# Summing state products by accumulating transposes in an audio tower's state-space scan

**Profile.** How to read it: one execution, slowest core, us unless ns; L and a number is a source line. 1 busy time by engine, 2 the same in 40 slices (tenths; PEclk the granted TensorE clock), 3 DMA queues, 4 the chain that set the end, 5 groups by cost and what they waited for, 6 DMA issues and landing times.

```text
span 2731.6 us, 28053 instructions
## 1 busy us (share of the span) xinstructions
PE 2462.6 (90%) x8396; PEld 1344.6 (49%) x8396; DVE 2217.7 (81%) x2187; ACT 1795.0 (66%) x3275; POOL 1746.1 (64%) x852
## 2 busy tenths in 40 slices
PE   5879899999989999998999999998999989889665
PEld 3435454554645445554544555454545545445233
DVE  4169797987979798897979889797988979798793
ACT  1364775867668586766769676676867677676552
POOL 0067575766858576775757577585857768476682
PEclk7879899998989999998999999899998989899887
DMA  3045253434535343453534354353435435343450
GB/s 127 0 112 131 80 125 88 126 77 124 123 84 122 94 129 77 135 115 88 125 88 127 76 140 110 95 119 99 121 74 135 109 98 124 94 109 77 125 123 15
DMA packets 160425, 282.80 MB, mean 104 GB/s; under 512 B 18113, under 2 KB 159105, under 8 KB 159506
## 3 DMA queue, kind: packets, MB, share of 16 engines
q1 hardware_dynamic: 151426, 271.78, 39.2%
q10 hardware_dynamic: 8848, 9.22, 1.1%
HBM read 271.71 MB, written 9.22 MB: 103 GB/s over the span
## 4 chain that ended last, share of the span: by engine, by line
PE 66%; ACT 12%; DVE 9%; issue 8%; POOL 3%; DVEq 0%; DMA 0%; ACTq 0%; POOLq 0%
PE y_acc L827 26%; PE ring L958 8%; PE ring L948 8%; PE ring L886 4%; DVE decay L1011 4%; PE ring L968 4%; PE ring L866 4%; ACT decay L649 3%; PE ring L840 3%; ACT region_pre L702 2%; PE ring L983 2%; PE ring L896 2%; PE ring L976 2%; ACT region_pre L711 2%; DVE work L1020 2%
## 5 line engine op out<-in xcount | busy, mean ns | idle before, releaser
L561 POOL TENSOR_TENSOR work<-du,b_rows 128x1000 f32<-128x1000 f32 x512 | 1191.6, 2351 | 113.5 <-PE y_acc L827 70.3
L827 PE MATMUL y_acc<-work,ident 128*128 128x500 f32 x2048 | 997.9, 624 | 41.6 <-POOL work L573 22.2
L1011 DVE TENSOR_TENSOR_SCAN decay<-decay,work 128x1000 f32<-128x1000 f32 x384 | 855.2, 2234 | 62.1 <-ACT decay L649 38.8
L649 ACT ACTIVATE decay<-delta,neg_a 128x500 f32<-128x500 f32 x1024 | 648.1, 673 | 277.0 <-DVE work L1020 240.7
L827 PEld LDWEIGHTS y_acc<-work,ident 128*128 128x128 f32 x2048 | 397.4, 202 | 481.5 <-issue 406.7
L573 POOL TENSOR_TENSOR work<-work,c_rows 128x1000 f32<-128x1000 f32 x128 | 295.8, 2311 | 289.7 <-DVE work L1011 289.6
L1020 DVE TENSOR_TENSOR work<-decay,c_rows 128x1000 f32<-128x1000 f32 x384 | 455.9, 1194 | 6.2
L1011 DVE TENSOR_TENSOR_SCAN work<-decay,work 128x1000 f32<-128x1000 f32 x128 | 286.1, 2235 | 34.2 <-ACT decay L649 34.0
L968 PE MATMUL ring<-region_pre,w_in 128*128 128x500 f32 x512 | 239.0, 613 | 31.9 <-ACT gate L754 31.2
L702 ACT ACTIVATE region_pre<-ring,neg_max 125x125 f32<-125x125 f32 x256 | 89.4, 365 | 245.0 <-DVE neg_max L1145 244.9
L948 PE MATMUL ring<-h,w_f 128*128 128x500 f32 x512 | 227.8, 589 | 1.4 <-ACT h L726 0.7
(11 more groups left out here) (147 smaller groups left out, 2834.3 us busy)
## 6 DMA issues: line engine op xcount, KB each, us to landing
b_rows<-bc_scratch SPq DMA_DIRECT2D x512, 250.0 KB, 3.6
c_rows<-bc_scratch SPq DMA_DIRECT2D x512, 250.0 KB, 4.1
out<-h ACTq DMA_DIRECT2D x16, 500.0 KB
region_mlp<-in_f_nat SPq DMA_DIRECT2D x1, 1024.0 KB
work<-in_up SPq DMA_DIRECT2D x1, 1024.0 KB, 9.0
work<-in_down SPq DMA_DIRECT2D x1, 1024.0 KB, 11.0
region_pre<-in_f_t SPq DMA_DIRECT2D x1, 1024.0 KB, 11.9
w_f<-in_f SPq DMA_DIRECT2D x1, 1024.0 KB, 13.1
```

The lines of the kernel that those rows point to most:

```text
L561: nc.gpsimd.tensor_tensor(work[:, f % W_SLOTS], du[:, HT * h:HT * h + HT, :], b_rows[:, f % B_SLOTS].unsqueeze(1).to_broadcast([P, HT, T]) ...
L649: ins_ = nc.scalar.activation(decay[:, f % DA_SLOTS, m * T:(m + 1) * T], delta[:, HT * h + m], ACT.Exp, scale=neg_a[:, HT * h + m, n:n + 1])
L827: ins_ = nc.tensor.matmul(y_acc[m][:, 0:T], ident[:, :], work[:, (past[s_term] + j) % W_SLOTS, m], start=(j % NS == 0), stop=last, skip_gr ...
L1011: nc.vector.tensor_tensor_scan(w if j in POOL_READS else a, a, w, 0.0, ALU.mult, ALU.add).then_inc(s_state, 1)
```

**Starting point.**

| | before |
|---|---|
| median of 3 runs | 2733.8 us (2722.69 to 2739.51) |
| profiled execution, its time | 2733.35 us |
| profiled execution, span | 2731.6 us |
| mean granted TensorE clock | 0.915 |
| PE busy (TensorE matmul) | 2462.6 us, 90% |
| PEld busy (TensorE weight load) | 1344.6 us, 49% |
| DVE busy (VectorE) | 2217.7 us, 81% |
| ACT busy (ScalarE) | 1795.0 us, 66% |
| POOL busy (GpSimd) | 1746.1 us, 64% |
| chain that ended last, by engine | PE 66%, ACT 12%, DVE 9%, issue 8%, POOL 3% |

**Computes.**

```python
u, res = jnp.split(x @ W_in, 2, axis=-1)
# u: 3-tap convolution over time, then silu
x_dbl = u @ W_x
dt, Bm, Cm = jnp.split(x_dbl, [DT_RANK, DT_RANK + D_STATE], axis=-1)
delta = jax.nn.softplus(dt @ W_dt + b_dt)
A = -jnp.exp(A_log)
deltaA = jnp.exp(jnp.einsum('bld,dn->bldn', delta, A))
deltaB_u = jnp.einsum('bld,bln->bldn', delta * u, Bm)
def step(h, inp):
    dA, dbu, c = inp
    h = dA * h + dbu
    y = jnp.einsum('bdn,bn->bd', h, c)
    return (h, y)
# y over time, then
y = y + u * D_param
y = y * jax.nn.silu(res)
return y @ W_out
```

**Modification.**

- `sum`: each unit is added by eight accumulating transposes (two channel tiles, four sequences; the data is the stationary operand and the identity moves), so that `y_acc` holds 125 tokens x (4 x 128) channels. When the 16 states of a half are in, ScalarE copies `y_acc` to SBUF (`yh` for the first half, `yz` for the second), TensorE turns it back with four transposes for each channel tile into a bank of the ring, and VectorE multiplies that with the gate (`zh`, `z`).
- GpSimd makes 10 of the 32 products with C, before 8.
- Ahead of an exponential or logarithm that follows another table, ScalarE loads `natural_log_exp_and_others`, which holds both.
- The four lists of stages have a new order.

```diff
-POOL_PAIRS = []
-POOL_READS = [3, 6, 9, 12, 19, 22, 25, 28]
+POOL_READS = [1, 4, 7, 10, 13, 17, 20, 23, 26, 29]
 PE_PLAN = """
-    v*2 qk*2 w_out*2 qk*2 w_out*2 score*3 turn_p sum*2 turn_p score sum pv sum turn_post turn_p sum turn_p
-    turn_post sum pv up*2 sum*2 f1*3 up sum up sum f1*2 sum f1*2 up sum f1 sum up f2*2 sum up sum up sum f2*2
-    sum sumsq sum down*4 sum*6 turn_pre*2 sum w_in*3 sum w_in*2 sum w_in*3 w_x sum w_dt*3 sum w_dt sum*3
+    qk v qk*2 yz*2 qk v w_out score w_out*2 score w_out turn_p sum score sum turn_p sum pv score turn_post sum*2
+    turn_post turn_p sum*2 up*2 sum*2 turn_p up pv up f1 up f1*2 sum f1*3 sum f1*2 sum up*2 sum*3 up f2 sum f2*3
+    sum*2 sumsq down*4 sum*3 yh sum*2 turn_pre*2 yh w_in*4 sum w_in*2 sum w_in*2 w_x sum w_dt*2 sum*2 w_dt sum
+    w_dt sum*3
 """
...
+        y_rows = sb("y_rows", [S, HT, NB * P])
...
+                    def exp_and_log():
+                        if table[0] != "exp":
+                            nc.scalar.preload_act_table_set("natural_log_exp_and_others")
+                            table[0] = "exp"
...
+                            exp_and_log()
                             for m in range(HT):
                                 ins_ = nc.scalar.activation(decay[:, f % DA_SLOTS, m * T:(m + 1) * T],
                                                             delta[:, HT * h + m], ACT.Exp,
                                                             scale=neg_a[:, HT * h + m, n:n + 1])
                             ins_.then_inc(s_decay, 1)
+
+                        def yh(m):
+                            act.wait_ge(s_sum, past[s_sum] + NS)
+                            if post:
+                                wait_tile(act, nth, "yz", m)
+                            nc.scalar.activation(y_rows[:, m], y_acc[m][0:S, :], ACT.Copy).then_inc(s_yh, 1)
+
+                        def yz(m):
+                            if past[s_sum]:
+                                act.wait_ge(s_sum, past[s_sum])
+                                wait_tile(act, nth - 1, "yh", m)
+                            nc.scalar.activation(y_rows[:, m], y_acc[m][0:S, :], ACT.Copy).then_inc(s_yz, 1)
...
                             for m in range(HT):
-                                ins_ = nc.tensor.matmul(y_acc[m][:, 0:T], ident[:, :],
-                                                        work[:, (past[s_term] + j) % W_SLOTS, m], start=(j % NS == 0),
-                                                        stop=last, skip_group_check=True)
-                            ins_.then_inc(s_sum, 2 if pair else 1)
+                                for b in range(NB):
+                                    ins_ = nc.tensor.matmul(y_acc[m][0:S, b * P:(b + 1) * P], w[:, m, b * S:(b + 1) * S],
+                                                            ident[:, :], start=(j % NS == 0 and b == 0),
+                                                            stop=(j % NS == NS - 1), is_transpose=True,
+                                                            skip_group_check=True)
+                            ins_.then_inc(s_sum, 1)
+
+                        def turn_y(name, m):
+                            wait_bank(pe, nth, name, m)
+                            for b in range(NB):
+                                mm = nc.tensor.transpose(bank(nth, name, m)[:, b * S:(b + 1) * S],
+                                                         y_rows[:, m, b * P:(b + 1) * P], ident[0:S, 0:S])
+                            mm.then_inc(s_tile, 1)
...
                         def zh(m):
-                            dve.wait_ge(s_sum, past[s_sum] + NS)
+                            wait_tile(dve, nth, "yh", m)
                             if post:
                                 wait_tile(dve, nth, "w_out", 1)
-                            nc.vector.tensor_tensor(gated[:, m], y_acc[m][:, 0:T], gate[:, c, m],
-                                                    ALU.mult).then_inc(s_zh, 1)
+                            nc.vector.tensor_tensor(gated[:, m], bank(nth, "yh", m)[:, 0:T], gate[:, c, m],
+                                                    ALU.mult).then_inc(s_tile_dve, 1)
```

More of the change, by code:

```diff
@@ L29 @@
 FAR = 1e30
-POOL_PAIRS = []
-POOL_READS = [3, 6, 9, 12, 19, 22, 25, 28]
+POOL_READS = [1, 4, 7, 10, 13, 17, 20, 23, 26, 29]
 VECTOR_READS = [j for j in range(UNITS) if j not in POOL_READS]
-SUMS = [j for j in range(UNITS) if j % 2 == 0 or j // 2 not in POOL_PAIRS]
 PE_PLAN = """
-    v*2 qk*2 w_out*2 qk*2 w_out*2 score*3 turn_p sum*2 turn_p score sum pv sum turn_post turn_p sum turn_p
-    turn_post sum pv up*2 sum*2 f1*3 up sum up sum f1*2 sum f1*2 up sum f1 sum up f2*2 sum up sum up sum f2*2
-    sum sumsq sum down*4 sum*6 turn_pre*2 sum w_in*3 sum w_in*2 sum w_in*3 w_x sum w_dt*3 sum w_dt sum*3
+    qk v qk*2 yz*2 qk v w_out score w_out*2 score w_out turn_p sum score sum turn_p sum pv score turn_post sum*2
+    turn_post turn_p sum*2 up*2 sum*2 turn_p up pv up f1 up f1*2 sum f1*3 sum f1*2 sum up*2 sum*3 up f2 sum f2*3
+    sum*2 sumsq down*4 sum*3 yh sum*2 turn_pre*2 yh w_in*4 sum w_in*2 sum w_in*2 w_x sum w_dt*2 sum*2 w_dt sum
+    w_dt sum*3
@@ L41 @@
 """
 ACT_PLAN = """
[L43 to L47, removed]
+    decay yz decay yz softmax decay softmax normalise decay normalise turn_p decay turn_p softmax pv decay*2
@@ L48 @@
+    norm_post softmax high normalise high decay*2 turn_p normalise decay gelu*2 square turn_p gelu pv square
+    gelu square f1 gelu decay f1 decay f1*2 square decay f1 square f1 decay f1 decay f1 decay gelu*2 decay
+    square decay gelu yh*2 decay*2 square*2 decay*4 norm_pre decay turn_pre*2 store decay w_in decay w_in*3
+    decay*2 gate silu gate silu*2 gate silu gate decay w_x decay abs decay abs keep soft_exp abs soft_log abs
+    soft_exp soft_log
 """
 DVE_PLAN = """
-    z v*2 z qk*2 w_out qk*2 state*2 w_out maxima read*2 invert maxima skip moments_post maxima state invert read
@@ L51 @@
[L51 to L55, removed]
+    qk v qk*2 z*2 qk v state maxima read w_out invert state skip maxima state w_out invert read moments_post
@@ L56 @@
+    maxima state invert read state shift_post state maxima read state invert read low_post state low_post state
+    read low_gelu state low_gelu*3 read low_gelu state*2 read state read state*2 read state low_gelu*2 read
+    state read state skip low_gelu state*2 f2 read*2 f2 state mean_sq state*2 read moments_pre rms_inv read down
+    shift_pre down zh state*2 zh read state*2 read conv*4 state read state read state*3 read*2 delta du
 """
 POOL_PLAN = """
-    term*5 root_post term*2 readp term*3 readp term*2 readp term*3 square_sum term square_sum readp term*2
@@ L59 @@
-    square_sum term square_sum*2 term square_sum*2 term*3 readp term rms readp root_pre term*4 readp term*2
-    readp term*2 delta du
-"""
-SCAN_STAGES = {"skip", "sum", "decay", "state", "read", "readp", "add", "term", "zh"}
-POST_STAGES = {"z", "w_out", "turn_post", "up", "sumsq", "down", "high", "gelu", "square", "store", "moments_post",
+    term*4 readp term*2 root_post term*2 readp term*3 readp term*4 square_sum*2 readp term square_sum*2 term
+    readp term square_sum term*2 readp term square_sum*2 term*3 rms readp root_pre term*3 readp term*3 readp
@@ L65 @@
+    term*2 readp delta du
+"""
+SCAN_STAGES = {"skip", "sum", "decay", "state", "read", "readp", "term", "yh", "zh"}
+POST_STAGES = {"yz", "z", "w_out", "turn_post", "up", "sumsq", "down", "high", "gelu", "square", "store", "moments_post",
                "shift_post", "norm_post", "low_post", "low_gelu", "mean_sq", "rms_inv", "root_post", "square_sum",
                "rms"}
-FREED_BY = dict(w_out="w_out", turn_post="low_post", up="gelu", sumsq="mean_sq", down="down", qk="qk", v="v",
+FREED_BY = dict(yh="zh", yz="z", w_out="w_out", turn_post="low_post", up="gelu", sumsq="mean_sq", down="down", qk="qk", v="v",
@@ L223, in build @@
         s_out = sem("s_out")
-        s_z = sem("s_z")
-        s_zh = sem("s_zh")
+        s_yz = sem("s_yz")
+        s_yh = sem("s_yh")
         s_read_pool = sem("s_read_pool")
@@ L231, in build @@
         s_read = sem("s_read")
-        s_pair_pool = sem("s_pair_pool")
         s_sum = sem("s_sum")
@@ L445, in increments @@
                     s_read: scan * len(VECTOR_READS), s_read_pool: scan * len(POOL_READS),
-                    s_pair_pool: scan * len(POOL_PAIRS),
-                    s_sum: scan * UNITS, s_z: post * HT, s_zh: scan * HT, s_var_post: post, s_root_post: post, s_xn_post: post * NB,
+                    s_sum: scan * UNITS, s_yz: post * HT, s_yh: scan * HT, s_var_post: post, s_root_post: post, s_xn_post: post * NB,
                     s_high: post * KD, s_low: post * KF, s_square: post * KF,
@@ L574, in readp @@
                                                     ALU.mult).then_inc(s_read_pool, 1)
[L576 to L583, removed]
                         def root_post(i):
@@ L624, in du_ @@
```

(50 more changed lines are left out.)

**Estimate beforehand.** The prediction took TensorE as the bound, passing to VectorE at 134 us a step; 134/0.92 = 146 us, 14 to 16 us less, so 16 scans save 225 to 255 us: 2733.8 becomes 2490 us, range 2380 to 2590.

**Effect.** The edit cost 1.2% of the run time.

The changed kernel took 2764.98 us (median of 4 runs, 2761.19 to 2766.74), the kernel before 2732.99 us; the ratio is 1.0119, with a 95% interval of 1.0085 to 1.0152. It is slower by about 1.2%, where about 9% faster was forecast.

The account below looks back on a forecast made before the run.

Parts of the forecast that it names:

- DVE gives two products of 1.19 us to GpSimd, 136 becomes 134: VectorE per 160 us window: handing two products with C to GpSimd lowers its busy time from 136 to 134 us.
- The rest of this sum: Step length: the bound passes from PE to DVE at 134 us; 134/0.92 = 146 us a step, 14 to 16 less.
- 92% of a step: Share of a step the leading engine is busy: 94% today, 92% expected with two engines near the limit.
- The cost of a sum: Sums on TensorE: 1.70 us each today, about 0.7 us less with eight transposes, 22 us off a step.
- passes the bound to the next busiest: Whole step: the bound moves from PE to DVE, at 134 us, with PE close behind.
- TensorE came out close: PE busy time: falls from 151 to about 131 us a step.
- the turning back: Turning y back on TensorE: 16 more transposes a step, about 2 us.
- its way to a slower kernel: Granted clock falls, transposes at half speed, 2.04 us a sum, ring stalls: about 2900 us; slower by over 1%: chance 0.05.
- five or six: ScalarE table loads of 1.28 us saved per step; with four copies of about 0.6 us, 113 becomes about 108 us.

**Why the prediction was wrong.**

The forecast was 2490 us with a range of 2380 to 2590; the kernel took 2764.98 us, 1.2% more than before.

**The main cause.** In the new order more VectorE instructions with two SBUF inputs start beside a running GpSimd instruction, and they are held until it ends: of the 320 long ones (500 elements a partition) 139 took over 1 us, before 52. The difference of the GELU went from 868 to 1467 ns, the skip term from 799 to 1800, the two convolution taps from 1145 and 1073 to 1240 and 1613, and the small instruction that makes the shift ahead of the MLP from 281 to 1963 ns (means). VectorE, which should have lost 38 us to GpSimd, was busy for 169 us more, and it was the fullest engine after the change: 148 of each 160 us, where 134 were forecast for a step. With these instructions made into reductions of one SBUF input, which GpSimd does not hold (656 to 674 ns each), and their arithmetic left out, the changed kernel took 2489.7 us instead of 2765; the same edit in the kernel before brought it only to 2678.2 us. So 10.5% of the time hung on the holds after the change and 2.4% before it. Taking the difference off, 1.0119 - 0.1051 + 0.0242 = 0.931, gives an estimate of 2544 us for the change without the extra holds, inside the range that was forecast. It takes the two effects as additive, which was not tested.

The Trainium skill, page "SBUF — State Buffer", section "Who interferes with whom", says that a VectorE instruction with two SBUF inputs contends with a GpSimd instruction that reads SBUF, that one with at most one SBUF input outside the two-port modes does not, and that `tensor_reduce` never does on trn2. This case's traces agree on each: a mean of 1800 ns against an undisturbed 731 for the skip term, 1160 to 1201 ns every time for the product that has one operand in PSUM, means of 656 to 674 ns for the reductions.

**The step that failed** is "DVE gives two products of 1.19 us to GpSimd, 136 becomes 134". It carried the measured means of the other VectorE instructions over to a new order. Those means were not costs of the instructions: they held 77 us of waiting for GpSimd, and in the old order GpSimd happened to be idle (for 12.3 us at a time) where most of the taps ran. The sign stood in the trace of the kernel before: a tap with a mean of 1145 ns and a median of 734. The rest of this sum held: VectorE became the fullest engine in place of TensorE, and it filled 92% of a step as assumed. At 134 us that would have been a step of 146 us; at 148 us it was 160.4. What was mis-sized is VectorE's 134 us.

**The new order is the part that brought it.** With the transposes put into the old order VectorE was busy for 2240 us, near the 2218 of before. With identity sums in the new order it was 2390 us, and with 8 products on GpSimd 2423, both as full of holds as with the whole change (153 and 143 instructions over 1 us, against 66 with the transposes in the old order). The exception is the shift ahead of the MLP, which is held in the old order too once the sums are transposes (1899 ns).

**The cost of a sum was right.** 1.70 us was to become about 1.0; it became 0.93 (24 records in 2.78 us); over the whole run, the stretches at the lower clock included, it went from 1.95 to 1.13. Putting the identity matmuls back into the new order made it 2894.6 us, so the transposes earn about 4% there. But alone they earn next to nothing: put into the old order, with the old table loads, the kernel took 0.996 of the time before, with TensorE and VectorE both busy for about 86% of a window. The forecast took for granted that an engine relieved of work passes the bound to the next busiest; in fixed lists it left idle time in both. Which wait keeps that step at its length was not settled, nor whether a better place for the copies and turns in the old lists would free it.

**TensorE came out close, with a loss by the clock.** It was to be busy for 131 us a step and was for 134. The sums fell from 998 to 581 us busy and the turning back added 49; that is 368 us, yet TensorE fell by only 234. The granted clock went from 0.915 to 0.874. Of the 512 records of the output projection, 126 started at the lower one of the two levels (1.2 instead of 2.4 GHz) before and 219 after; they took 629 and 641 ns there, 386 and 389 at the upper level, and the projection went from 144.7 to 172.5 us. The down projection went from 119.2 to 142.7. The prediction named a falling clock as its way to a slower kernel, with transposes at half speed and nothing gained per sum. The clock did fall, but only 569 of the 4096 transposes of the sums started at the lower level (421 ns, against 276). All told it explains at most the missing 134 us of TensorE's time, on an engine that was no longer the fullest. Where the holds were taken out the clock was back at 0.909, with the same transposes in a shorter step.

**ScalarE was right.** Table loads fell from 218 to 125, 93 of 1.28 us or 5.8 a step, against "five or six"; ACT busy fell from 1795 to 1704 us. What that is worth in time was not tested by itself; ScalarE had slack, 113 of 160 us busy before.

**Splitting the GpSimd products in two** confirms the mechanism with no arithmetic left out: GpSimd was busy for 103 us more, VectorE for 85 us less, and the kernel took 2667.6 us, 0.972 of the time before, where the change as made took 1.012. It took away only part of the holds: 169 of the 320 instructions still took over 1 us, most of them 1 to 1.8 us, six of them 8.3 to 8.4.

**What to carry to other kernels.**

Before stages are reordered, list the VectorE instructions with two SBUF inputs and what GpSimd runs beside them: their cost is not their mean in the old trace but their undisturbed time plus, for each meeting, what is left of the running GpSimd instruction (here 0.73 against 2.65 us), and at times of a row of them (up to 8.8 us). A mean well above the median of the same shape is the mark of such a wait, even though the profile counts it as busy. Where the meeting can't be avoided, shorter GpSimd instructions can cost less (2667.6 against 2765 us here). An operand in PSUM may serve as well: the instructions that had one were not held, but no run moved one there.

**What the hardware showed that was not expected.**

- A held VectorE instruction is recorded as busy, so 86% of DVE was partly waiting: with the same list of stages and no holds it was 2073 in place of 2387 us.
- A hold can outlast one GpSimd instruction: a tap of the kernel before that started at 1061.57 us took 4.17 us, beside two GpSimd products back to back (4.58 us from 1060.62), and a difference of the GELU at 2436.02 us took 8.83 us beside five in a row. In the kernel before, 5 of the 52 instructions over 1 us waited so, in the changed kernel none of 139, with halved products 6 of 169. What decides whether one gets in behind the first GpSimd instruction stays open.
- Halving the GpSimd instructions was a gain of 97 us, although each half cost 1303 ns against 2399 for the whole.
- The clock stayed high through transposes and rose after them. 25 records of three sums ran in 1225.8 to 1228.4 us at a granted clock of 1.00, behind ordinary matmuls. In 1312.67 to 1319.49 us the clock was at 0.50, TensorE first idle, then busy with transposes alone (of the sums, and of the normalised rows ahead of the MLP), and from 1319.49 us on it was at 1.00. On this point the Trainium skill, page "TensorE: Matmul & The Clock Gate", section "Part 4: PE-mode transpose", says the fast clock does not engage for transposes. These traces differ, and decide for this kernel.

```profile
1225.80:1228.40 2.60, 2.60 (x25) 1.00 0.31 94
1312.67:1319.49 6.82, 4.71 (x22) 0.50 0.42 145
1319.49:1326.00 6.51, 4.14 (x31) 1.00 0.26 87
```

(windows of PE in the changed kernel: PE busy and records, granted clock, DMA share, GB/s.)
